# Weight stage: x is loaded between the second trip's weights, and q, kv and o weights get semaphores of their own

**Profiler page.** One profiled execution on the slowest core, in us unless ns is written; L12 is line 12 of the kernel. 1 busy time (PEld: TensorE's weight loads), 2 busy tenths in 40 slices (PEclk: granted clock), 3 DMA queues, 4 the chain that ended last, 5 costly groups with the idle time before them and its releaser, 6 DMA issues. The chain is left out here.

```text
span 2225.4 us, 47924 instructions
## 1 busy us (share of the span) xinstructions
PE 2010.4 (90%) x13206; PEld 1618.2 (73%) x13207; DVE 1465.6 (66%) x4548; ACT 1233.0 (55%) x3635; POOL 1008.9 (45%) x1526
## 2 busy tenths in 40 slices
PE   6869999999999999978699999999999997599992
PEld 4658887888888788856577777877778776466771
DVE  2856766676666676649577777777777776753335
ACT  3536666666666666644366666666666664133330
POOL 0224444444444444434365555555555552176661
PEclk9789999999999999998799999999999996599996
DMA  9340000000000000016700100100010005132225
GB/s 236 87 129 1 0 14 21 0 0 14 21 0 0 24 12 0 0 37 195 230 20 14 35 19 14 40 14 16 19 33 16 19 10 192 56 102 86 87 88 210
DMA packets 77783, 117.52 MB, mean 53 GB/s; under 512 B 13025, under 2 KB 57442, under 8 KB 77090
## 3 DMA queue, kind: packets, MB, share of 16 engines
q1 hardware_dynamic: 65794, 91.98, 13.5%
q0 software_dynamic: 7584, 20.72, 3.0%
q10 hardware_dynamic: 4352, 4.20, 0.6%
HBM read 78.73 MB, written 38.14 MB: 53 GB/s over the span
## 5 line engine op out<-in xcount | busy, mean ns | idle before, releaser
L681 POOL TENSOR_SCALAR la_probs<-la_probs,la_inverse 128x512 f32<-128x512 f32 (+3 forms) x512 | 264.4, 537 | 406.9 <-DVE la_inverse L982 406.9
L681 POOL TENSOR_SCALAR ga_probs<-ga_probs,ga_inverse 128x512 f32<-128x512 f32 (+3 forms) x512 | 264.6, 538 | 255.0 <-DVE ga_inverse L982 252.9
L974 DVE CUSTOM_DVE_ANT_0 la_probs<-la_ps_s,mask 128x512 f32<-128x512 f32 (+3 forms) x512 | 240.4, 489 | 200.1 <-PE la_ps_s L746 187.0
L974 DVE CUSTOM_DVE_ANT_0 ga_probs<-ga_ps_s,mask 128x512 f32<-128x512 f32 (+3 forms) x512 | 235.6, 483 | 150.8 <-PE ga_ps_s L746 149.6
L877 ACT ACTIVATE ga_probs<-ga_probs,ga_neg_max 128x512 f32<-128x512 f32 (+3 forms) x512 | 285.0, 557 | 60.9 <-DVE ga_neg_max L974 60.8
L877 ACT ACTIVATE la_probs<-la_probs,la_neg_max 128x512 f32<-128x512 f32 (+3 forms) x512 | 285.9, 559 | 28.8 <-DVE la_neg_max L974 28.8
L746 PE MATMUL la_ps_s<-la_keys,la_qt_hi 128*128 128x512 f32 (+3 forms) x1024 | 257.9, 339 | 6.3 <-DMA la_keys<-scratch_lk 4.7
L761 PE MATMUL ga_ps_t<-ident,ga_probs 128*128 128x128 f32 x1280 | 206.1, 276 | 1.5 <-POOL ga_probs L681 0.5
L761 PE MATMUL la_ps_t<-ident,la_probs 128*128 128x128 f32 x1280 | 202.8, 273 | 1.7 <-POOL la_probs L681 0.8
L668 POOL TENSOR_TENSOR ga_q_tok<-ga_rot_a,ga_rot_b 128x512 f32<-128x512 f32 x128 | 164.0, 1281 | 86.3 <-DVE ga_rot_b L957 84.8
L746 PE MATMUL ga_ps_s<-ga_keys,ga_qt_hi 128*128 128x512 f32 (+3 forms) x512 | 178.8, 362 | 15.7 <-DVE ga_neg_max L974 15.6
(11 more groups left out here) (318 smaller groups left out, 5195.1 us busy)
## 6 DMA issues: line engine op xcount, KB each, us to landing
ga_keys<-scratch_fk SPq DMA_DIRECT2D x32, 256.0 KB, 2.6
w_lo<-in_L_ffn_w SPq DMA_DIRECT2D x8, 1024.0 KB, 11.1
w_lo<-scratch_expert_rows SPq DMA_DIRECT2D x3, 2048.0 KB, 12.3
lw_raw_o<-in_L_attn_o_w SPq DMA_DIRECT2D x8, 512.0 KB, 11.2
x_res<-in_L_attn_hidden_states SPq DMA_DIRECT2D x2, 2048.0 KB, 22.5
ga_values<-scratch_fv SPq DMA_DIRECT2D x32, 128.0 KB, 2.0
lw_raw_q<-in_L_attn_q_b_w SPq DMA_DIRECT2D x8, 384.0 KB, 5.6
lw_raw_q<-in_L_attn_q_b_w SPq DMA_DIRECT2D x16, 192.0 KB, 6.3
```

The lines of the kernel that those rows point to most:

```text
L681: last = nc.gpsimd.tensor_scalar(pr, pr, inverse[k % P_RING][:, c:c + 1], 1.0, ALU.mult, ALU.mult)
L974: nc.vector.tensor_tensor_reduce(out=probs[k % P_RING][:, P_OFF[q]:P_OFF[q] + nk], in0=ps_s[(3 * k + n) % 2][:, col:col + nk], in1=mask[:, ...
```

**Starting point.**

| what | value |
|---|---|
| time before, median of 3 | 2229.97 us (2229.25 to 2230.00) |
| profiled execution, its own time | 2227.16 us |
| its span in the profile | 2225.4 us |
| PE / DVE / ACT / POOL busy share of the span | 90% / 66% / 55% / 45% |

**Reference program.**

```python
x = hidden_states                                    # (4, 512, 256) f32
# layer 1: latent attention, 32 heads, q rank 192, kv rank 64
h = layernorm(x)
q = rms_norm(h @ q_a_w) @ q_b_w                      # q_b_w (192, 32*192)
kv = rms_norm(c_kv) @ kv_b_w                         # kv_b_w (64, 32*256)
scores = (q_pass @ k_pass.T + rope(q_rot) @ rope(k_rot).T) * scale
x = x + (softmax(causal(scores)) @ v).reshape(...) @ o_w   # o_w (32*128, 256)
# layer 2: grouped attention and a top-4 mixture of 16 experts
x = x + ffn(layernorm(x), ...)
```

**Modification.** Each group of tiles has three semaphores, `q_loaded`, `kv_loaded` and `o_loaded`, in place of one that counted all five DMAs. TensorE waits for the q semaphore ahead of the q transposes, for the kv one ahead of the kv transposes, and for the o one ahead of the products. The load of x moves from behind the first trip's weights to between groups n = 1 and n = 2 of the second trip.

```diff
--- before.py
+++ after.py
@@ -105,7 +105,8 @@
         ps_q = [psum(f"ps_q{u}") for u in range(G)]
         ps_kv = [psum(f"ps_kv{u}") for u in range(G)]
 
-        raw_loaded, x_loaded = [sems(f"raw_loaded{n}") for n in range(U // L)], sems("x_loaded")
+        q_loaded, kv_loaded, o_loaded = ([sems(f"{t}_loaded{n}") for n in range(U // L)] for t in ("q", "kv", "o"))
+        x_loaded = sems("x_loaded")
         q_ready = sems("q_ready")
         kv_ready = sems("kv_ready")
         q_turned = sems("q_turned")
@@ -133,13 +134,13 @@
                     if i:
                         sp.wait_ge(lo_done, U * (i - 1) + L * (n + 1))
                     q1, q2, kv = (t[n][:].rearrange("p l h n -> p (l h n)") for t in (raw_q1, raw_q2, raw_kv))
-                    sp.dma_start(q1, wq_dram[i, n, 0:P]).then_inc(raw_loaded[n], 16)
-                    sp.dma_start(q2[0:64], wq_dram[i, n, P:QLR]).then_inc(raw_loaded[n], 16)
-                    sp.dma_start(q2[64:P], wq_dram[i, n, P:QLR]).then_inc(raw_loaded[n], 16)
-                    sp.dma_start(kv, kvb_dram[i, n]).then_inc(raw_loaded[n], 16)
-                    sp.dma_start(raw_o[n][:].rearrange("p l h n -> p (l h) n"), o_dram[i, n]).then_inc(raw_loaded[n], 16)
-                if i == 0:
-                    sp.dma_start(x_res[:], hbm["L0_attn_hidden_states"].rearrange("b (j p) d -> p (b j) d", p=P)).then_inc(x_loaded, 16)
+                    sp.dma_start(q1, wq_dram[i, n, 0:P]).then_inc(q_loaded[n], 16)
+                    sp.dma_start(q2[0:64], wq_dram[i, n, P:QLR]).then_inc(q_loaded[n], 16)
+                    sp.dma_start(q2[64:P], wq_dram[i, n, P:QLR]).then_inc(q_loaded[n], 16)
+                    sp.dma_start(kv, kvb_dram[i, n]).then_inc(kv_loaded[n], 16)
+                    sp.dma_start(raw_o[n][:].rearrange("p l h n -> p (l h) n"), o_dram[i, n]).then_inc(o_loaded[n], 16)
+                    if i == TRIPS - 1 and n == G // L - 1:
+                        sp.dma_start(x_res[:], hbm["L0_attn_hidden_states"].rearrange("b (j p) d -> p (b j) d", p=P)).then_inc(x_loaded, 16)
             following.load(sp, hbm)
             sp.wait_ge(x_loaded, 16)
 
@@ -153,11 +154,11 @@
         @block.tensor
         def _(pe):
             for base in range(0, NH // 2, G):
-                loads = 80 * (base // U + 1)
+                trip = base // U + 1
                 for u in range(G):
                     n, m = (base + u) % U // L, u % L
                     if m == 0:
-                        pe.wait_ge(raw_loaded[n], loads)
+                        pe.wait_ge(q_loaded[n], 48 * trip)
                     if base:
                         pe.wait_ge(lo_done, base - G + u + 1)
                     for h in range(2):
@@ -166,6 +167,8 @@
                     last.then_inc(q_ready, 1)
                 for u in range(G):
                     n, m = (base + u) % U // L, u % L
+                    if m == 0:
+                        pe.wait_ge(kv_loaded[n], 16 * trip)
                     for h in range(2):
                         for part in range(2):
                             last = nc.tensor.transpose(ps_kv[u][:, 128 * h + 64 * part:128 * h + 64 * part + 64],
@@ -173,6 +176,8 @@
                     last.then_inc(kv_ready, 1)
                 for u in range(G):
                     n, m = (base + u) % U // L, u % L
+                    if m == 0:
+                        pe.wait_ge(o_loaded[n], 16 * trip)
                     pe.wait_ge(q_turned, base + u + 1)
                     pe.wait_ge(kv_turned, base + u + 1)
                     for h in range(2):
```

**After the run.** The edit hardly moved the run time (-0.29%).

| | median | runs | ratio to before, 95% interval |
|---|---|---|---|
| before | 2229.7 us | 2222.19 to 2231.65 (6) | |
| the change | 2222.8 us | 2220.04 to 2225.09 (6) | 0.9971 [0.9959, 0.9983] |

The change is faster by 0.29%, 6.5 us with an interval of 3.8 to 9.1 us. The profiled execution of the change took 2225.09 us (span 2223.3 us), the slowest of its six; that of the kernel before 2227.16 us.

A forecast was written before the change was run, and what follows sets the result against it. Input DMAs were taken to pace the weight stage, VectorE's chain to end it: statistics to 63.5 us, plus 3.4, 5.25 and 4.5, about 76.7 us. The stage ending 7 us sooner gave 2222.8 us, range 2217.0 to 2229.0.

The forecast's parts named there:

- DMA sets the pace, the bytes are the same, so the last landing stays at about 65 us: Weight stage, 0-60 us: 16 DMA engines busy nearly all the time, TensorE waiting; last o weights still land at about 65 us.
- The last o landing stays the last wait, and two units of products stand behind it: TensorE's tail: 65.2 us landing, two units of products 5.9 us, copy and split 2.4 us, ending at 73.5 us.
- x lands at 56 to 57 us, after base 8 is through, and sets the statistics: VectorE: x issued at about 33 us, taking 22.5 us; statistics of about 6.5 us end near 63.5 instead of 68.8 us.
- The chain of statistics, rstd, layer norm and four units of splits on VectorE sets the end, at 76.7 us: Weight stage's end: after statistics near 63.5 us, rstd 3.4, layer norm 5.25, splits 4.5 us; longer than TensorE's 73.5 us.
- the forecast gain of 7 us: Weight stage's end moves from 83.6 to about 76.5 us, and later stages keep the gain.
- The DMA queue does not run dry without x, since base 0 also finishes earlier: DMA queue behind the first trip's weights: reloads keep it fed without x, as base 0 finishes earlier; no size given.
- The strongest rival, x landing at 64 us or later and the stage ending at about 86 us: Weight stage: late x delays kv copies, queue gaps delay o by 3 to 4 us; 2232.5 us in all; chance of slower 0.05.

**Why the prediction was right in its time, and where its steps missed.**

All traces side by side (starts in us from the span's start). TensorE takes four units of two heads at a time: base 0 are the first four units, base 8 are units 8 to 11, base 12 the last four. For each four it transposes the q weights, then the kv weights, then multiplies. "Statistics" are VectorE's `bn_stats` and `bn_aggr` of x, which it runs behind base 8; "kv copies" are its copies of the transposed kv weights, for which the products wait; the last split is its last subtraction, with which the stage ends (last column: its end). The second traces of the kernel before and of the semaphores alone come from another chip than the other experiments.

| kernel | base 0's kv transposes | base 8's kv transposes | fall to half clock | statistics | kv copies of base 12 | last split ends |
|---|---|---|---|---|---|---|
| before | 23.34 | 52.45 | 65.6 | 62.47 | 68.77 | 83.56 |
| before, second trace | 18.96 | 48.50 | 49.3 | 64.08 | 70.37 | 85.19 |
| change | 17.11 | 44.68 | 46.3 | 59.65 | 65.95 | 80.75 |
| change, second trace | 17.28 | 45.38 | 58.6 | 55.40 | 62.47 | 77.94 |
| semaphores alone | 16.45 | 48.70 | 46.5 | 64.81 | 71.11 | 85.92 |
| semaphores alone, second trace | 15.96 | 44.35 | 44.7 | 60.25 | 66.55 | 81.36 |
| x moved alone | 19.36 | 46.93 | 58.6 | 56.95 | 67.27 | 82.74 |
| change, 14 of 16 statistics left out | 17.23 | 44.79 | 46.4 | 59.79 | 62.77 | 77.48 |

**The main cause.** The weight stage ends earlier because the kv copies of its last four units (base 12) start earlier, at 65.95 and 62.47 us in two traces of the change against 68.77 and 70.37 us in two of the kernel before. From these copies to the last split every trace takes 14.7 to 15.5 us, four units of products at half clock (2.95 us each) and the tail of copy and split. The next stage started at 81.08 and 78.26 us, against 83.89 and 85.50 us: 5.0 us earlier on the mean. The end of the stage carries the time of the program: in the seven traces of kernels that compute everything, the time of the execution less the end of its last split is 2142.7 to 2145.9 us. The timed difference is 6.5 us (3.8 to 9.1) in the first series and a ratio of 0.9961 (5.8 to 11.8 us) in the second. What remains beyond 5 us is not located: from the start of the next stage to the start of the last combining operation the kernel before took 2138.9 and 2141.2 us, the change 2139.6 and 2137.9 us, a spread as large as the remainder.

Two things stand ahead of base 12's products, and the later of them sets the start: the statistics on VectorE, which begin when base 8 is through, and the landing of the last group of weights.

- The end of base 8, with 6.3 us of statistics behind it. It was the later one in the first trace of the change, where the first product waited 1.76 us for the kv copies, in the second trace before (3.99 us) and in both traces with the semaphores alone (4.03 and 4.31 us). The change makes base 8 earlier: its kv transposes began at 44.7 and 45.4 us, at 52.5 and 48.5 us before. Much of this is won at the very start. With q semaphores of their own the transposes do not wait for the o weights behind them, base 0's kv transposes begin at 17.1 and 17.3 us in place of 23.3 and 19.0 us, and from there TensorE works up to base 8 with pauses under 1 us. With the semaphores alone base 0 was as early, but then base 8 waited 4.75 and 1.83 us for q weights that stood behind x.
- The landing of the last group. It was the later one in the second trace of the change, where the clock had held through base 8, and with x moved alone in the same state of the clock. In the first trace before the two were nearly level: the o weights ended a wait at 65.24 us, and the products then waited only 0.49 us for the kv copies. With x moved alone TensorE waited for the o weights until 64.64 us; with the whole change it went on with the q weights at 59.85 us, and both the copies and the last split came 4.80 us sooner. Two things are in this figure: the last o load was issued at 47.75 us in place of 50.39 us, and the transposes waited for q weights only. It is one pair of traces, but the times bear it out: in one series the medians with x moved alone and with the whole change were 2225.85 and 2220.81 us. So adding the semaphores to the move is worth about 5 us.

Alone, the semaphores measured 0.9973 [0.9957, 0.9990] and the move 0.9986 [0.9974, 0.9999]; the whole change measured 0.9971 [0.9959, 0.9983] and 0.9961 [0.9947, 0.9974]. That the move of x adds anything to the semaphores is not shown by these times. The two traces of the semaphores alone (last split 85.9 and 81.4 us) come from executions of 2229.37 and 2224.44 us, and four of its twelve times lay at 2216.37 to 2219.36 us, about the fastest of the whole change in the same series (2219.18 us) or below it. By the 2142.7 to 2145.9 us that follow the last split, such an execution would end its stage at about 70 to 77 us, an estimate; no trace caught one, and how it gets there stays open.

**The prediction, step by step.** It forecast 2222.8 us and the median was 2222.8 us, but the way there was not as told, and that the two figures are equal is luck.

- *DMA sets the pace, the bytes are the same, so the last landing stays at about 65 us:* right in part. The 16 engines stayed at a share of 0.98 to 1.09 from 30 to 60 us. But the landing did not stay: the share fell under 0.3 at about 62.6 and 63.4 us in the two traces of the change, and at 64.6 and 59.6 us in the two before, so the end of the input transfers moves by 5 us between executions of one kernel.
- *The last o landing stays the last wait, and two units of products stand behind it:* wrong. In no trace of the change does a product wait for o. All four units of products stood behind the kv copies, the first at 66.49 us.
- *x lands at 56 to 57 us, after base 8 is through, and sets the statistics:* wrong on both terms. x was issued at 36.56 us, not at about 33 us, took 13.7 us, where the trace before had 22.5 us, and landed at 50.3 us. (The terms as given, 33 and 22.5 us, make 55.5 us.) Base 8 was not through: its last split ended at 59.7 us, as TensorE ran its products at half clock, for which the sum had no term. Statistics ended at 66.0 us, forecast 63.5 us. Their length was put at about 6.5 us, though the terms given for it (16 x 0.41 and 1.15 us) add up to 7.7 us; the operations overlap, and 6.3 us passed.
- *The chain of statistics, rstd, layer norm and four units of splits on VectorE sets the end, at 76.7 us:* wrong. Three units of splits did run up against it, but the fourth waited 1.32 us for ScalarE, and that for TensorE. The end was 80.75 us in the first trace and 77.94 us in the second, so the forecast gain of 7 us was 2.8 and 5.6 us against the first trace before, and 5.0 us between the means of two traces each.
- *The DMA queue does not run dry without x, since base 0 also finishes earlier:* right. The second trip's first reload was issued at 27.42 us, not at 33.66 us, and from 28 to 32 us the DMA share was 0.83 and 0.86 (0.80 and 0.69 in the second trace). With x moved alone, where base 0 starts later, it was 0.02 from 28 to 30 us.
- *The strongest rival, x landing at 64 us or later and the stage ending at about 86 us:* it did not come; x landed at 50.3 us.
- The figure hit also because the kernel before is often slower than its first trace, from which the stage's 83.6 us were taken: that execution took 2227.16 us, the median was 2229.7 us, and the stage ended at 85.19 us in the second trace. A stage gain smaller than forecast thus still gave the forecast time.

**The clock.** In a profile's clock column the start of the stage reads 1.00, but the first four units' products took 1.97 us for eight matmuls, as at the half clock, where later ones took 1.10 us. The durations halved at about 41.7 us in the first trace before and at 32.5 us in the first trace of the change, so they are the surer sign. From base 8's kv transposes to the statistics the three traces with the clock held took 10.02 us each, and the five that fell ahead of the products or in them 15.0 to 16.1 us. The clock is worth 5 to 6 us there, and it moved the last split of the change by 2.8 us, as the q weights then set it. In all eight traces the products of base 12 ran at half clock. The state in base 8 is not the order's alone: the same kernel fell at 46.3 us in one execution and at 58.6 us in another. Before the fall at 46.3 us TensorE had done transposes only from 41.6 to 45.8 us, with one wait of 0.90 us; in the other execution it did the same from 42.3 to 46.5 us, with one wait of 0.89 us, and did not fall. The Trainium skill, TensorE: Matmul & The Clock Gate, "What's actually happening", says of the cold start that it is run-variable, the same kernel giving other counts of cold matmuls from run to run. The two traces of the change agree: their matmul durations halved at 32.5 us in one and at about 34.7 us in the other. Here the fall moved as well, by 12.3 us. What decides where it comes was not tried.

**The queue.** With the semaphores alone TensorE waited 4.75 and 1.83 us in base 8 for q weights that stood behind x, and in the two traces of the whole change, where x came after them, it did not wait for them. The Trainium skill, DMA: Bandwidth & Descriptors, "Queues, rings and completion order", says that each DMA engine takes the descriptors of a ring in their order; the traces agree, as a load moved ahead delays what is issued after it.

**What to carry to other kernels.**

Find the last thing that starts the tail, then ask which two waits stand before it: taking one of them may give little until the other goes too, as x moved alone ended the traced stage only 0.8 us earlier. When an operation is placed on an in-order engine between two steps of the main chain (here statistics ahead of the kv copies), its price is on the path whenever the step before it is late. Placing the kv copies ahead of the statistics was not tried. A sum that rests on matmul durations should be worked out at both clock levels, and a stage should be traced twice before a difference of 3 us is believed.

**What the runs showed that was not expected.**

- One kernel, two executions: the half clock began at 46.3 us in one and at 58.6 us in the other, and its weight stage ended 2.8 us apart. In the kernel before the fall was at 65.6 and at 49.3 us.
- The landing of the same loads moves from run to run: base 8's wait for weights ended at 51.43 and 47.47 us in the kernel before, at 46.80 and 43.33 us with the semaphores alone.
- With the semaphores alone the times spread over 14.7 us (2216.37 to 2231.07 us), with the whole change in the same series over 4.6 us.
- The 2 MB load of x took 22.5 us where it was issued at 17.07 us, its issue alone 4.38 us, and 13.7 us where it was issued at 36.56 us with an issue of 0.51 us.
